# Embedding moved into the attention stage, with h0 and h1 kept on chip and the turns written out

**Profiler page.** How to read it: one execution, slowest core, us unless ns; L and a number is a source line. 1 busy time by engine, 2 the same in 40 slices (tenths; PEclk the granted TensorE clock), 3 DMA queues, 4 the chain that set the end, 5 groups by cost and what they waited for, 6 DMA issues and landing times. The chain is left out here.

```text
span 986.0 us, 17652 instructions
## 1 busy us (share of the span) xinstructions
PE 823.4 (83%) x6264; PEld 726.0 (74%) x6264; DVE 510.7 (52%) x1280; ACT 493.0 (50%) x1314; POOL 186.2 (19%) x283
## 2 busy tenths in 40 slices
PE   0029999999999999997666677768989999999998
PEld 0019898989898989896555566556877888898887
DVE  4954343434343434335566465643867666565574
ACT  2315434343434343433256576865645556665664
POOL 6320202020101010101201122110102506024060
PEclk9999999999999999998878788998989999999999
DMA  7244243423242324253301011102000000000000
GB/s 205 71 140 80 66 89 64 88 64 88 64 88 64 88 64 88 64 121 84 89 1 57 2 57 58 58 3 84 1 1 1 1 13 5 2 17 1 17 1 17
DMA packets 42230, 53.27 MB, mean 54 GB/s; under 512 B 5120, under 2 KB 37248, under 8 KB 42176
## 3 DMA queue, kind: packets, MB, share of 16 engines
q1 hardware_dynamic: 34704, 39.35, 16.7%
q0 software_dynamic: 2544, 9.05, 3.1%
q10 hardware_dynamic: 4928, 4.17, 2.0%
HBM read 35.25 MB, written 17.30 MB: 53 GB/s over the span
## 5 line engine op out<-in xcount | busy, mean ns | idle before, releaser
L1526 DVE TENSOR_TENSOR ffn_hid_lo<-ffn_gelu,ffn_hid_hi 128x512 fp32r<-128x512 f32 x120 | 97.1, 812 | 108.6 <-ACT ffn_hid_hi L1500 107.5
L1454 PE MATMUL ffn_ps_out<-ffn_weights_w,ffn_hid_hi 128*128 128x384 f32 x480 | 145.7, 360 | 3.1 <-DVE ffn_hid_lo L1526 2.6
L1496 ACT ACTIVATE ffn_gelu<-ffn_ring,ffn_b 128x512 f32<-128x512 f32 x120 | 82.2, 685 | 116.2 <-PE ffn_ring L1443 112.4
L1455 PE MATMUL ffn_ps_out<-ffn_weights_w,ffn_hid_lo 128*128 128x192 f32 x480 | 121.2, 252 | 0.0
L545 POOL TENSOR_SCALAR attn_probs<-attn_probs,attn_inverse 128x128 f32<-128x128 f32 x128 | 47.7, 373 | 336.8 <-DVE attn_inverse L770 329.0
L1454 PEld LDWEIGHTS ffn_ps_out<-ffn_weights_w,ffn_hid_hi 128*128 128x128 f32 x480 | 90.9, 189 | 11.1 <-DVE ffn_hid_lo L1526 4.6
L1455 PEld LDWEIGHTS ffn_ps_out<-ffn_weights_w,ffn_hid_lo 128*128 128x128 f32 x480 | 92.0, 192 | 4.1
L692 ACT ACTIVATE attn_probs<-ps_scores,attn_neg_max 128x128 f32<-128x128 f32 x128 | 45.2, 365 | 86.4 <-DVE attn_neg_max L766 86.4
L1500 ACT ACTIVATE ffn_hid_hi<-ffn_gelu 128x512 fp32r<-128x512 f32 x120 | 75.8, 632 | 3.8
L1084 ACT ACTIVATE mix_probs<-mix_ps_scores,mix_neg_max 128x128 f32<-128x128 f32 x192 | 67.3, 390 | 19.7 <-DVE mix_neg_max L1183 19.7
L564 PE MATMUL ring<-ident,attn_xn 128*128 128x128 f32 x32 | 5.7, 304 | 73.7 <-DVE attn_xn L735 73.7
(11 more groups left out here) (280 smaller groups left out, 2219.3 us busy)
## 6 DMA issues: line engine op xcount, KB each, us to landing
v_rows<-attn_v_flat SPq DMA_DIRECT2D x16, 768.0 KB, 3.3
attn_v_rows<-v_rows SPq DMA_DIRECT2D x128, 96.0 KB, 3.7
mix_stage<-in_w POOLq DMA_DIRECT2D x5, 576.0 KB, 6.6
embed_stage_main<-in_w_qkv SPq DMA_DIRECT2D x3, 768.0 KB, 4.5
mix_stage<-in_w POOLq DMA_DIRECT2D x10, 192.0 KB, 3.3
mix_stage<-in_w POOLq DMA_DIRECT2D x5, 384.0 KB, 5.0
attn_xin<-h_rows ACTq DMA_DIRECT2D x8, 192.0 KB, 4.8
last_emb<-h_rows SPq DMA_DIRECT2D x8, 192.0 KB, 3.1
```

The lines of the kernel that those rows point to most:

```text
L1454: nc.tensor.matmul(ps_out[:, b, 0:2 * D], hid_hi[:, i % 3, tile], w2[:, c, :, :], start=c == 0, stop=False)
L1455: last = nc.tensor.matmul(ps_out[:, b, 0:D], hid_lo[:, i % 3, tile], w2[:, c, 0, :], start=False, stop=c == HC - 1)
L1496: nc.scalar.activation(gelu[:, i % 2, :], ring[:, bank("L1", i), :], ACT.Gelu, bias=b1[:, f * HC + c:f * HC + c + 1]).then_inc(chunk_read, 1)
L1526: nc.vector.tensor_tensor(hid_lo[:, i % 3, :], gelu[:, i % 2, :], raw(hid_hi[:, i % 3, :]), ALU.subtract).then_inc(lo_ready, 1)
```

**Starting point.**

- median of 3 runs: 981.79 us (979.93 to 983.83)
- profiled execution's own span: 986.0 us
- TensorE (PE) matmul busy: 823.4 us, 83%
- VectorE (DVE) busy: 510.7 us, 52%
- ScalarE (ACT) busy: 493.0 us, 50%
- GpSimd (POOL) busy: 186.2 us, 19%
- first TensorE matmul: 67.75 us
- first scores of the last turn: 434.95 us

**Computes.**

```python
emb = token_emb[ids] + type_emb[mask] + pos_emb            # tok
h = (emb - mean) * rsqrt(var + 1e-12) * gamma + beta
x = layernorm(h)                                           # attn
q, k, v = split(x @ W_qkv + b_qkv)     # reshaped to (b, 8, n, 192)
out = softmax(q @ k.T) / sqrt(192) @ v
h = h + out.reshape(b, n, 1536) @ W_proj + b_proj
h = h + ffn(layernorm(h))              # mixer, mlp, top-2 of 4 experts
```

**Patch.** The block `embed` is gone. The attention block gathers the token rows into `h` (the tensor `hin`, kept on chip) unit by unit. The embedding of a unit is cut in nine parts, all on VectorE: unit 0 first, unit 1 between the Q/K steps of the way in, unit u + 2 in turn u. Norm and residual read `h`, the output projection is added into `h`, and one store per turn still writes h1 (later stages read it), but nothing of attention or mixer reads h0 or h1 back. The q weights' low part stays with VectorE, k moves to GpSimd; weights are loaded in the order v, q, k. The loop over turns is written out.

```diff
-def embed(nc, keep, dram):
...
 
+        h = keep["hin"]
+        stage = [(sb(f"stage_main{i}", [P, QKV])[:, :], sb(f"stage_tail{i}", [TAIL, QKV])[:, :]) for i in range(2)]
+        stage.append((v_raw[:, 0:QKV], v_raw[0:TAIL, QKV:2 * QKV]))
-        WAY_IN = "N0 N1 N2 N3 N4 N5 X0 V0 V1 V2 " + " ".join(f"Q{i}" for i in range(QK_SLOTS))
+        WAY_IN = " ".join(f"A{i}" for i in range(EMBED_PARTS)) + " N0 N1 N2 N3 N4 N5 X0 W0 V0 V1 V2 Q0 Q1 " + " ".join(f"A{EMBED_PARTS + i} Q{2 + 2 * i} Q{3 + 2 * i}" for i in range(EMBED_PARTS)) + " Q20 Q21 Q22 Q23"
         TURN = """S0 +N0 +N1 S1 +N2 I0 V3 +N3 +N4 V4 +N5 I1 S2 V5 +X0 S3 T0 +Q0 I2 I3 +Q1 T1 +Q2 M0 R0 -Z0 +Q3 +Q4 +Q5 M1 R1
-                  -Z1 -Z2 +Q6 +Q7 T2 +Q8 +Q9 O0 +Q10 O1 T3 -Z3 -Z4 +Q11 O2 M2 R2 -Z5 -Z6 -Z7 +V0 O3 +Q12 F0 -Z8 -Z9 +Q13 M3 R3
-                  -Z10 -Z11 -Z12 -Z13 -Z14 +V1 +Q14 +Q15 +V2 +Q16 O4 +Q17 +Q18 O5 +Q19 +Q20 +Q21 +Q22 +Q23 O6 O7 -Z15 F1"""
+                  -Z1 -Z2 +Q6 +B0 +Q7 T2 +Q8 +B1 +Q9 O0 +Q10 O1 T3 -Z3 -Z4 +Q11 +B2 O2 M2 R2 -Z5 -Z6 -Z7 +V0 O3 +Q12 F0 -Z8 -Z9 +Q13 M3 R3
+                  -Z10 -Z11 -Z12 -Z13 -Z14 +V1 +Q14 +B3 +Q15 +V2 +Q16 +B4 O4 +Q17 +B5 +Q18 O5 +Q19 +B6 +Q20 +Q21 +B7 +Q22 +Q23 +B8 O6 O7 -Z15 F1"""
             walk(0, way_in, do)
-            with engine.Fori(0, UNITS - 1) as turn:
+            for turn in range(UNITS - 1):
                 walk(turn, plan(TURN)[0], do)
@@ sync
+            load_weights(W_V)
+            sp.wait_ge(token_rows[0], 16 * UNIT)
+            load_weights(W_Q)
+            load_weights(W_K)
@@ gpsimd
+            gather(0)
+            gather(1)
...
+            weight_lows(W_V)
+            weight_lows(W_K)
+            for unit in range(2, UNITS):
+                gather(unit)
             (then the mixer's weights, then the turns' normalising)
@@ tensor
+                if slot < 0 and s == 0:
+                    pe.wait_ge(weights_lo[W_K if is_k else W_Q], 1)
@@ scalar
+            weight_his(W_V)
+            weight_his(W_Q)
+            turns({"S": exps, ..., "W": lambda *_: weight_his(W_K)})
@@ vector
+            def embed(unit, part):
+                mine = h[:, tiles(unit), :]
+                if part == 0:
+                    dve.wait_ge(token_rows[unit], 16 * UNIT)
+                    for t in range(unit * UNIT, (unit + 1) * UNIT):
+                        last = nc.vector.scalar_tensor_tensor(out=h[:, t, :], in0=step_up[:, :], scalar=type_id[:, t:t + 1], in1=h[:, t, :], op0=ALU.mult, op1=ALU.add)
+                    emb_steps.then(last)
+                elif part == 1:
+                    emb_steps.then(nc.vector.tensor_tensor(mine, mine, wide(first), ALU.add))
+                elif part == 2:
+                    moments_of(...)
+                elif part < 3 + ROOT_PARTS:
+                    inverse_root(...)
+                elif part == 3 + ROOT_PARTS:
+                    for b in range(UNIT):
+                        last = nc.vector.tensor_scalar(h[:, unit * UNIT + b, :], ..., ALU.subtract, ALU.mult)
+                    emb_steps.then(last)
+                else:
+                    emb_steps.then(nc.vector.tensor_tensor(mine, mine, wide(gamma), ALU.mult))
+                    emb_steps.then(nc.vector.tensor_tensor(mine, mine, wide(beta), ALU.add))
+            (A: embed(unit 0, then 1), B: embed(turn + 2), W: low part of the q weights)
             def finish(turn, b, slot, hi, source):
-                nc.vector.tensor_tensor(h1[:, b, :], out_of(b), residual[:, b, :], ALU.add).then_inc(out_read.sem, 1)
+                nc.vector.tensor_tensor(h[:, t, :], out_of(b), h[:, t, :], ALU.add).then_inc(out_read.sem, 1)
```

More of the change, by code:

```diff
@@ L187, in mixer_input @@
         nc.vector.tensor_copy(zn[:, :, D:D + TAIL], zn[:, :, MAIN:D]).then_inc(norm["zn_ready"], 1)
-TAKE = TILES // 2
-EARLY = TILES - 2
-def embed(nc, keep, dram):
[L198 to L321, removed]
-                steps.then(nc.vector.tensor_tensor(emb[t][:, :, :], emb[t][:, :, :], wide(gamma), ALU.mult))
-                nc.vector.tensor_tensor(emb[t][:, :, :], emb[t][:, :, :], wide(beta), ALU.add).then_inc(h0_ready, 1)
-            prepare()
-            for t in range(TAKES):
-                dve.wait_ge(hi_ready, t + 1)
-                main_lo_of(nc.vector, t)
-                tail_lo_of(nc.vector, t)
-                sums_and_roots(t)
-            gain_and_shift(0)
-            gain_and_shift(1)
@@ L348, in attention @@
     KTILES = CHUNKS + PAIRS
+    EMBED_PARTS = 3 + ROOT_PARTS + 2
     with ExitStack() as ctx:
@@ L357, in attention @@
         b_proj = sb("b_proj", [P, D])
-        xin = sb("xin", [P, UNIT, D])
+        ids = sb("ids", [P, 2, TILES], I32)
+        type_id = sb("type_id", [P, TILES])
+        pos, types = sb("pos", [P, D]), sb("types", [P, 2, D])
+        first, step_up = sb("first", [P, D]), sb("step_up", [P, D])
+        gamma, beta = sb("gamma", [P, D]), sb("beta", [P, D])
+        emb_stats, emb_moments = sb("emb_stats", [P, UNIT, 6]), sb("emb_moments", [P, UNIT, 2])
+        emb_half, emb_guess, emb_rstd, emb_work = (sb(n, [P, UNIT]) for n in ("emb_half", "emb_guess", "emb_rstd", "emb_work"))
+        h = keep["hin"]
         xn = sb("xn", [P, UNIT, MAIN + 2 * TAIL])
@@ L368, in attention @@
         mixed_rows = sb("mixed_rows", [P, KTILES, P])
-        residual, h1 = (keep["last_emb"][:, i * UNIT:(i + 1) * UNIT, :] for i in range(2))
+        v_raw = v_rows[:, :, :, :].rearrange("p b g d -> p (b g d)")
+        stage = [(sb(f"stage_main{i}", [P, QKV])[:, :], sb(f"stage_tail{i}", [TAIL, QKV])[:, :]) for i in range(2)]
+        stage.append((v_raw[:, 0:QKV], v_raw[0:TAIL, QKV:2 * QKV]))
         neg_max = sb("neg_max", [P, QUADS, QUAD])
@@ L449, in attention @@
         v_rows_loaded = Signal(sem("v_rows_loaded"), UNIT, 1, step=16 * CHUNKS)
-        residual_loaded = Signal(sem("residual_loaded"), 1, step=16)
         residual_biased = Signal(sem("residual_biased"), 1)
-        h1_stored = [Signal(sem(f"h1_stored{b}"), 1, lent=1, step=16) for b in range(UNIT)]
+        h1_stored = sem("h1_stored")
+        ids_loaded, rows_loaded, pos_loaded = sem("ids_loaded"), sem("rows_loaded"), sem("pos_loaded")
+        token_rows = [sem(f"token_rows{u}") for u in range(UNITS)]
+        weights_loaded, weights_hi, weights_lo = ([sem(f"weights_{n}{i}") for i in range(3)] for n in ("loaded", "hi", "lo"))
+        ident_ready, low_ready = sem("ident_ready"), sem("low_ready")
+        pool_main = [sem(f"pool_main{i}") for i in range(3)]
+        setup_step = Signal(sem("setup_step"), 0)
+        emb_step = Signal(sem("emb_step"), 0)
         biases_loaded = sem("biases_loaded")
@@ L457, in attention, with main_lo_of, tail_lo_of @@
         block = ctx.enter_context(nc.Block())
-        rows = lambda turn: bass.ds(turn * UT, UT)
+        rows = lambda turn: slice(turn * UT, (turn + 1) * UT)
+        tiles = lambda unit: slice(unit * UNIT, (unit + 1) * UNIT)
+        W_Q, W_K, W_V = range(3)
+        def main_lo_of(engine, i):
+            main_hi, main_lo, _ = keep["w_qkv"][i]
+            return engine.tensor_tensor(main_lo, stage[i][0], raw(main_hi), ALU.subtract)
+        def tail_lo_of(engine, i):
+            stack = keep["w_qkv"][i][2]
+            return engine.tensor_tensor(stack[TAIL:P, :], stage[i][1], raw(stack[0:TAIL, :]), ALU.subtract)
         last_v = lambda i, more: [slot for kind, n, slot, _, _ in plan(TURN, more)[0] if (kind, n) == ("V", i)][0]
@@ L473, in wait_emptied, with turns @@
                 engine.wait_ge(emptied[name].sem, emptied[name].at(turn, event))
-        def turns(engine, do, ahead=None):
+        def turns(do):
             Place.last = False
             walk(0, way_in, do)
-            with engine.Fori(0, UNITS - 1) as turn:
-                if ahead:
-                    ahead(turn)
+            for turn in range(UNITS - 1):
                 walk(turn, plan(TURN)[0], do)
@@ L502, in move_v, with store @@
                     sp.dma_start(v_rows[c * GROUP:(c + 1) * GROUP, b, :, :], back[c]).then_inc(v_rows_loaded.sem, 16)
-            def store(turn, b):
-                sp.wait_ge(out_read.sem, out_read.at(turn, b))
-                sp.dma_start(dram["h1"][bass.ds(turn * UT + b * P, P), :], h1[:, b, :]).then_inc(h1_stored[b].sem, 16)
-            def body(turn, more):
+            def store(turn):
+                sp.wait_ge(out_read.sem, out_read.at(turn, UNIT - 1))
+                sp.dma_start(dram["h1"][rows(turn), :].rearrange("(b p) d -> p b d", p=P), h[:, tiles(turn), :]).then_inc(h1_stored, 16)
@@ new lines, in load_weights @@
+            def load_weights(i):
+                main, tail = stage[i]
+                cut = dram["w_qkv"][:, i * QKV:(i + 1) * QKV]
+                sp.dma_start(main, cut[0:MAIN, :]).then_inc(weights_loaded[i], 16)
+                sp.dma_start(tail, cut[MAIN:D, :]).then_inc(weights_loaded[i], 16)
+            sp.dma_start(ids[:, :, :], dram["ids"].rearrange("p (a b) -> p a b", a=2)).then_inc(ids_loaded, 16)
```

(104 more changed lines are left out.)

43 lines of the change are left out of this document (25 added, 18 removed).

**Effect.** Run time went down by 4.2%.

The changed kernel takes 940.42 us, the median of 4 runs (939.01 to 946.77), against 982.26 us for the kernel before beside it: a ratio of 0.958 (95% interval 0.954 to 0.961), about 42 us less. The profiled execution's own span fell from 986.0 to 937.6 us. The page's busy times hardly moved: TensorE 816.1 us (87% of the shorter span), VectorE 526.9, ScalarE 487.3, GpSimd 192.2.

The account below looks back on a forecast made before the run. TensorE has next to nothing to do up to the first K projection and is the bound after it. In us: 981.8 − 39.5 (K start) + 1 (clock) + 1 (first turn) + 2 (embedding) − 1 (reloads, loop) = 945, range 934 to 956.

Parts of the forecast that it names:

- the main mechanism: Start of the kernel: the long wait before the first K projection goes, K starting at about 36 us instead of 75.6.
- The head: Everything up to the first K matmul: K starts at about 36 us instead of 75.6, a gain of about 39.5.
- The token rows: Start of the kernel: ids at 3 us, two gathers at the pace of 1.25 us, landed by 8 us.
- 2 to 3 us more because both run beside GpSimd's weight halves: Before the first transposes: extra time for the first two tiles' embedding and norm, 2 to 3 us, giving 24 us.
- A third term: Before the first transposes: the norm after the embedding of two tiles takes 6.5 us.
- The chain behind the transposes: Before K: ScalarE rounds K weights behind the splits, 3 us, then GpSimd makes low halves, twice 3.41 us.
- The clock: Between V and K: TensorE waits for K and may run some matmuls at the low clock again, 1 us lost.
- Turn 0: First turn: GpSimd can normalise only at 62 us, first probabilities at 64; 0 to 4 us lost, 1 likely.
- The embedding in the turns: VectorE in the turns: some 6.5 us of embedding per turn costs 0.3 us a turn, 2 us in all.
- Dropped reloads and loop: In the turns: dropped reloads and loop turns save about 1 us.
- 42.43 of 43 us busy: Middle turn: TensorE is the bound, busy 42.43 of 43 us, so VectorE's work there is mostly hidden.
- The strongest way to the other side: In the turns: embedding in VectorE's strict order delays the ring by 6 us in each of 7 turns, about 985 us.

**Why the prediction was right.**

The kernel before spent its first 75.6 us embedding all sixteen tiles, storing and reloading them, before TensorE's first K projection. The main cause of the gain is that only the first two tiles are now embedded first: K starts at 41.94 us, the turns at 59.29 instead of 91.01, which is 31.7 of the 42 us. The other large part is turns 1 to 6, 10.3 us shorter. The kernel before with its loop written out and x requested earlier, which has the old head and turns as short as the new ones, took 968.2 us; the 27.8 us from there to 940.4 are the head's 31.4 less 2.4 that turn 0 gives back, to within the spread of the later stages. The prediction of 945 us (934 to 956) held against 940.4, with the main mechanism right. That it came so near is partly luck: the head gave 6.8 us less up to the first scores than forecast, and turns 1 to 6 gave 11.3 us more.

- **The head, forecast 39.5 us at the K start, measured 33.7.** K was forecast at 36 us, and two terms were too small. The token rows were to be there by 8 us and came at 11.7; with the weights held back they still came at 11.5, so it is not the weights in the queue. And "2 to 3 us more because both run beside GpSimd's weight halves" should have been much more for one step: two instructions took 6.97 us instead of 0.75. The trace of the kernel before could have given it: the same operation on eight tiles took 8.30 us beside GpSimd's V halves and 2.72 without them. A third term was too large, the norm, 6.5 us forecast and 4.6 measured. With those halves moved to VectorE, 3.5 us of added work in the same queue, the transposes came 2.8 us earlier. The chain behind the transposes (ScalarE's rounding, then GpSimd's K halves) was seen rightly and took 12.5 us against 12 forecast from 24 to 36.
- **The clock, forecast 1 us, measured 2.** Between V and K TensorE sat idle for 4.4 us, fell to the low clock and stayed there to 46.7 us; from K to the first scores it took 17.35 us instead of the 15.38 before. With K rounded early, where K came at 44.3 us and the clock was high from there on, the same stretch took 15.18 us.
- **Turn 0, forecast a loss of 0 to 4 us, measured 2.4 against the later turns (1.8 against turn 0 before), by another mechanism.** The number fell inside by luck. GpSimd was to come late with its normalising. It was not late: it waited 1.9 us for VectorE, which had been stopped in two small norm steps (1.32 and 1.38 us instead of 0.17) by GpSimd's passes over the mixer's weights. With these passes moved behind turn 0's normalising the turn took 47.66 us instead of 50.03.
- **The embedding in the turns, forecast 2 us lost, measured nothing.** With the arithmetic of units 2 to 7 left out the turns took the same 47.57 us. TensorE was busy 46.97 us of such a turn. That the four buffers of the ring took up what VectorE's longer list delayed is the likely reason; it was not tried by itself.
- **Dropped reloads and loop, forecast 1 us, measured 10.3 over six turns.** This is the term that was mis-sized most, and what paid for the head. The old loop written out alone took turns from 49.29 to 48.24 us and the kernel from 982.4 to 970.1 us (part of that in later stages, at a higher clock); requesting x earlier besides took the turns to 47.66, and 47.57 is the changed kernel's. The forecast took "42.43 of 43 us busy" for a full TensorE. That window, 208 to 251 us, was not a whole turn. It left out the first 19.55 us of the turn that began at 188.45, and there TensorE was idle for 1.9 us, 1.1 of them because the transposes waited for a norm whose x had landed late; of the next turn it caught 0.57 us of the same wait. Over turns 1 to 6 that wait was 6.0 us in all, and 0.2 with the loop written out.
- **The strongest way to the other side**, VectorE's list holding up the ring by 6 us a turn, did not come about in any part.

What stretched the VectorE instructions is seen best with K rounded early: two steps on 128x2 numbers, 0.17 us each elsewhere, took 3.27 us each, ending with the GpSimd passes of 3.44 and 3.42 us beside them. The Trainium skill ("SBUF — State Buffer", SBUF: two separate sides) says that GpSimd and VectorE share a port pair as an exclusive lock, where VectorE's instruction is in a 2-port mode or has two inputs in SBUF and GpSimd's reads SBUF: the one that starts first has the pair for its whole length, and "the other fully blocks". The rows agree: the two steps were stretched to the pass's end, whatever their size, and not by a share of bandwidth. The statistics instructions, which have one SBUF input, took 0.62 us beside a GpSimd pass as they did alone.

**What to carry to other kernels.**

Write out what the first tile needs before TensorE can start, and put nothing else ahead of it, on any engine. Two engines that block each other are not parallel: give the short chain its engine alone and hold the other back with a wait, since leaving it to landing times cost this kernel 7.6 us in one profile and not in another. Read "TensorE is busy" over one whole turn of the loop, from mark to mark: a window that misses part of it can hide a microsecond, which returns every turn.

**What the runs showed of the hardware.**

- A VectorE instruction on 128x2 numbers, 0.17 us alone, took 3.27 us beside a GpSimd pass of 3.44 us over 128x1536. It goes both ways: GpSimd's own half took 4.34 us where it began during VectorE's pass over q (33.10 to 34.85 us), 3.41 us elsewhere.
- An indirect gather of 128 rows of 192 numbers had its rows in use about 7 us after its issue, with 1.2 MB of weights in the queues or without (the rows were there at 11.7 and 11.5 us); small loads ran beside it in both.
- A hardware loop of seven turns cost 1.05 us a turn over the same turns written out. VectorE's wait for x was 0.5 us a turn longer with it, and TensorE's wait for the norm 1 us a turn longer (6.0 against 0.2 us over six turns).
- The same mixer code took 188.2 to 194.5 us with 37.6 to 58.0 us of it at the low clock, which is as much as several of the differences measured here.
